# Graph attention on one core: unrolled TensorE program, mask loads per tile, second edge pass from one tensor

**Profiler page.** How to read it: one execution, slowest core, us unless ns; L and a number is a source line. 1 busy time by engine, 2 the same in 40 slices (tenths; PEclk the granted TensorE clock), 3 DMA queues, 4 the chain that set the end, 5 groups by cost and what they waited for, 6 DMA issues and landing times.

```text
span 1456.5 us, 73059 instructions
## 1 busy us (share of the span) xinstructions
PE 1231.1 (85%) x33312; PEld 1188.1 (82%) x33312; DVE 1343.0 (92%) x2155; ACT 1252.1 (86%) x1393; POOL 478.7 (33%) x325
## 2 busy tenths in 40 slices
PE   5699969989799897999889896998869899887980
PEld 4699969988698897989878886988868899887980
DVE  2698999999999999999999999999998989999986
ACT  2999998999799996999979998799968989888940
POOL 1003233432333432243243334244231342334332
PEclk9799989999899998999999999999999999989995
DMA  9634275574648554575736637566554755537151
GB/s 152 106 75 81 49 105 98 101 144 68 84 105 131 106 95 64 97 127 97 119 76 111 113 78 103 105 107 126 76 79 97 121 95 79 87 75 133 47 89 59
DMA packets 112274, 140.51 MB, mean 96 GB/s; under 512 B 5264, under 2 KB 102672, under 8 KB 111952
## 3 DMA queue, kind: packets, MB, share of 16 engines
q0 software_dynamic: 66032, 66.07, 40.6%
q1 hardware_dynamic: 44960, 67.84, 14.2%
q10 hardware_dynamic: 960, 1.70, 0.4%
HBM read 219.09 MB, written 17.17 MB: 162 GB/s over the span
## 4 chain that ended last, share of the span: by engine, by line
PE 52%; DVE 20%; issue 14%; ACT 8%; DMA 3%; POOL 2%; DVEq 0%; SPq 0%; ACTq 0%; POOLq 0%
PE acc L753 45%; ACT s L427 7%; PE hp L735 6%; DVE gn L515 4%; DVE gn L510 4%; POOL s_head L344 1%; DMA att<-scratch_beta 1%; DVE vh L649 1%; DVE v L642 1%; DVE met_adj L523 1%; DVE s_head L582 1%; DVE att L656 1%; POOL r_head L347 1%; DVE bn_row L627 1%; DVE att L568 1%
## 5 line engine op out<-in xcount | busy, mean ns | idle before, releaser
L753 PEld LDWEIGHTS acc<-vh,gn 128*128 128x128 fp8e4 x32768 | 1100.5, 99 | 205.0 <-issue 186.8
L753 PE MATMUL acc<-vh,gn 128*128 128x65 f16 x32768 | 1116.3, 196 | 174.9 <-issue 142.5
L427 ACT ACTIVATE s<-sbc,lc 128x1024 int8<-128x1024 f32 x1024 | 1084.7, 1144 | 26.6 <-DVE gn L510 20.5
L510 DVE TENSOR_TENSOR gn<-s,m 128x2048 uint16<-128x2048 uint16 x256 | 311.3, 1216 | 5.1 <-ACT s L427 4.2
L515 DVE TENSOR_TENSOR gn<-gn,m 128x2048 uint16<-128x2048 uint16 x256 | 312.3, 1220 | 2.4
L338 POOL TENSOR_SCALAR m_head<-s_head 128x8 f32<-128x8 f32 x64 | 13.3, 208 | 824.2 <-DVE s_head L573 824.2
L344 POOL TENSOR_SCALAR s_head<-s_head 128x8 f32<-128x8 f32 x64 | 173.3, 2708 | 27.2 <-DVE s_head L582 27.2
L347 POOL TENSOR_TENSOR r_head<-s_head,exponent 128x8 f32<-128x8 f32 x64 | 144.1, 2252 | 5.3
L735 PE MATMUL hp<-wa,xT 128*128 128x264 f32 x448 | 128.2, 408 | 4.8 <-issue 2.6
L393 ACT ACTIVATE hs<-hp 128x264 f32<-128x264 f32 x128 | 49.4, 386 | 86.5 <-PE hp L735 85.9
L649 DVE TENSOR_TENSOR vh<-v,vh 128x520 f16<-128x520 f32 x128 | 83.5, 693 | 27.0 <-ACT vh L436 27.0
(11 more groups left out here) (56 smaller groups left out, 590.2 us busy)
## 6 DMA issues: line engine op xcount, KB each, us to landing
m<-in_adjT POOLq DMA_DIRECT2D x64, 512.0 KB, 13.0
sbc<-scratch_rows SPq DMA_DIRECT2D x64, 512.0 KB, 5.3
out<-att SPq DMA_DIRECT2D x16, 1024.0 KB, 5.4
att<-in_x POOLq DMA_DIRECT2D x15, 1024.0 KB, 10.2
att<-scratch_beta POOLq DMA_DIRECT2D x15, 1024.0 KB, 9.8
xT<-in_xT SPq DMA_DIRECT2D x56, 256.0 KB, 3.4
gn<-in_xT ACTq DMA_DIRECT2D x3, 512.0 KB, 5.7
m<-in_x SPq DMA_DIRECT2D x1, 1024.0 KB, 7.9
```

The costliest lines, as they stand in the source:

```text
L427: ins = act.activation(s8[:, n % S_SLOTS, j, :], sbc[:, k % SBC_SLOTS, :], ACT.Sign, bias=nd, scale=-1.0)
L510: dve.tensor_tensor(u16(gn[:, n % GN_SLOTS, 0, :, :]), u16(s8[:, n % S_SLOTS, :, :]), u16(mask_of(n)), ALU.bitwise_and).then_inc(and_made, 1)
L753: ins = pe.matmul(out[:, f * E1:(f + 1) * E1], mask, vh[:, h, j, f, part, :], start=(j == 0 and it % 3 == 0 and f == 0 and part == 0), sto ...
```

**Timings so far.**

| | before |
|---|---|
| median of 3 runs | 1456.01 us (1447.11 to 1465.63) |
| profiled execution, its own time | 1458.26 us |
| span of that execution | 1456.5 us |
| busy, PE / PEld | 1231.1 us (85%) / 1188.1 us (82%) |
| busy, DVE / ACT / POOL | 1343.0 us (92%) / 1252.1 us (86%) / 478.7 us (33%) |
| chain that ended last | PE 52%, DVE 20%, issue 14%, ACT 8% |
| mask load, 512 KB, issue to landing | 13.0 us |
| addition of x / of beta, 1024 KB, issue to landing | 10.2 us / 9.8 us |

**Task.**

```python
h = einsum('bnd,hde->bhne', x, W)                      # 4 heads, 64 wide
e_src, e_dst = h @ a_src[0], h @ a_dst[0]              # one number per node and head
weight = leaky_relu(e_src[i] + e_dst[j], 0.01)         # where adj[i, j] == 1
attention = softmax(where(adj == 0, -1e9, weight), axis=j)
dst = attention @ h + bias
out = relu(dst) + h
out = (out - mean) / sqrt(var + 1e-6) * ln_gamma + ln_beta   # per node and head
result = layernorm(x + concat_heads(out))              # per node, eps 1e-5
```

**Modification.** TensorE's hardware loop becomes a Python loop, so that its program is laid out for all eight graphs; the steps of a semaphore that only served the loop go away. The sign activation (Sign) becomes Identity with a scale of 2^124 and a bias made by three small VectorE operations for each half (`nb`), so that its bytes saturate to 0x7F or 0x80. The mask bytes are turned from 0x38 to 0xC0 in place by a further VectorE operation per mask chunk (`check_mask`, now done ahead of the quads that use it), and the AND of the first pass then leaves 0x40 or 0x80. The second pass takes 0x40 from 0x80 with one tensor as its source, where it took two tensors before. Mask loads are issued per tile (four of 128 KB in place of one of 512 KB), and the additions of x and beta to the result by DMA in two halves each.

```diff
@@ TensorE
-                    pe.wait_ge(u_made, b * UB + u + FIRST - 1)
+                    if b * UB + u >= 2:
+                        pe.wait_ge(u_made, b * UB + u - 1)
...
-                        stand(pe)
                         quad(u, c)
...
-            with pe.Fori(0, B - 1) as b:
-                batch(b, True)
-            batch(B - 1, False)
+            for b in range(B):
+                batch(b, b + 1 < B)
@@ ScalarE, signs
-                    nd = lc[:, b % 2, c // 2, H + h, (c % 2) * JQ + j:(c % 2) * JQ + j + 1]
-                    ins = act.activation(s8[:, n % S_SLOTS, j, :], sbc[:, k % SBC_SLOTS, :], ACT.Sign,
-                                         bias=nd, scale=-1.0)
+                    odd = nb[:, b % 2, c // 2, h, (c % 2) * JQ + j:(c % 2) * JQ + j + 1]
+                    ins = act.activation(s8[:, n % S_SLOTS, j, :], sbc[:, k % SBC_SLOTS, :], ACT.Identity,
+                                         bias=odd, scale=SIGN_SCALE)
@@ VectorE, make_logits
+                odd = nb[:, b % 2, q, :, :]
+                dve.tensor_scalar(odd.bitcast(I32), dst[:, H:2 * H, :].bitcast(I32), -2, None, ALU.bitwise_and)\
+                    .then_inc(nb_step, 1)
+                dve.wait_ge(nb_step, 2 * r + 1)
+                dve.tensor_scalar(odd, odd, ZERO_STEP, -SIGN_SCALE, ALU.subtract, ALU.mult).then_inc(nb_step, 1)
+                dve.wait_ge(nb_step, 2 * r + 2)
+                dve.tensor_scalar(odd.bitcast(I32), odd.bitcast(I32), 1, None, ALU.bitwise_or).then_inc(nb_made, 1)
@@ VectorE, keep_signs, other_signs, check_mask
-                    dve.wait_ge(m_in[r % 2][c], (r // 2 + 1) * 16)
+                    dve.wait_ge(m_spread, 4 * r + c + 1)
...
-                dve.tensor_tensor(u16(gn[:, n % GN_SLOTS, 1, :, :]), u16(gn[:, n % GN_SLOTS, 0, :, :]),
-                                  u16(mask_of(n)), ALU.bitwise_xor).then_inc(xor_made, 1)
+                dve.tensor_scalar(u16(gn[:, n % GN_SLOTS, 1, :, :]), u16(gn[:, n % GN_SLOTS, 0, :, :]),
+                                  0x8080, 1, ALU.bitwise_and, ALU.logical_shift_right).then_inc(xor_made, 1)
...
-                dve.wait_ge(m_in[r % 2][c], (r // 2 + 1) * 16)
+                dve.wait_ge(m_in[r % 2][c], (r // 2 + 1) * 16 * JQ)
                 dve.wait_ge(*((m_checked, k) if k else (m_zeroed, 1)))
                 dve.tensor_tensor(u16(met_adj[:]), u16(met_adj[:]), bits, ALU.bitwise_or).then_inc(m_checked, 1)
+                dve.wait_ge(m_checked, k + 1)
+                dve.tensor_scalar(bits, bits, 0x3030, 2, ALU.bitwise_and, ALU.logical_shift_left).then_inc(m_spread, 1)
@@ VectorE, order of the steps
+                if n < H:
+                    check_mask(n)
                 if n < NQ:
                     keep_signs(n)
...
-                if c == 1 and k < U:
-                    check_mask(k)
+                if c == 2 and k + H - 1 < U and k > 0:
+                    check_mask(k + H - 1)
@@ GpSimd
-                    pool.wait_ge(xor_made, 16 * (r - 2) + 12 + c + 1)
-                    pool.wait_ge(m_checked, 4 * (r - 2) + c + 1)
-                pool.dma_start(m8[:, r % 2, c * JQ:(c + 1) * JQ, :], adjT_d[r // 2, r % 2, c]).then_inc(m_in[r % 2][c], 16)
+                    pool.wait_ge(and_made, 16 * (r - 2) + 12 + c + 1)
+                pool.dma_start(m8[:, r % 2, c * JQ + t, :], adjT_d[r // 2, r % 2, c, :, t, :]).then_inc(m_in[r % 2][c], 16)
...
-                if c == 0 and k + 4 < U:
-                    load_mask(k // H + 1, k % H)
+                if k + 4 < U:
+                    load_mask(k // H + 1, k % H, c)
...
-                if n % 16 == 11 and 27 <= n < NQ + 11:
-                    add_x((n - 27) // 16)
-                if n % 16 == 14 and 30 <= n < NQ + 14:
-                    add_beta((n - 30) // 16)
+                if n % 16 in (11, 12) and 27 <= n < NQ + 11:
+                    add_x((n - 27) // 16, n % 16 - 11)
+                if n % 16 in (14, 15) and 30 <= n < NQ + 14:
+                    add_beta((n - 30) // 16, n % 16 - 14)
```

More of the change, by code:

```diff
@@ L31 @@
 ONE_BITS = 0x38
+SIGN_SCALE = 2.0 ** 124
+ZERO_STEP = 2.0 ** -60 * (1.0 + 2.0 ** -23)
 FIRST = 2
@@ L90, in main_path @@
         lc = sb("lc", [P, 2, 2, 2 * H, IT])
+        nb = sb("nb", [P, 2, 2, H, IT])
         er = sb("er", [P, 2, 3, 2, H, IT])
@@ L142, in main_path @@
         lc_made = sem("lc_made")
+        nb_step = sem("nb_step")
+        nb_made = sem("nb_made")
         sl_made = sem("sl_made")
@@ L151, in main_path @@
         m_checked = sem("m_checked")
+        m_spread = sem("m_spread")
         h_checked = sem("h_checked")
@@ L168, in main_path @@
         z_made = sem("z_made")
-        x_added = [sem(f"x_added{i}") for i in range(2)]
-        beta_added = [sem(f"beta_added{i}") for i in range(2)]
+        x_added = [[sem(f"x_added{i}_{j}") for j in range(2)] for i in range(2)]
+        beta_added = [[sem(f"beta_added{i}_{j}") for j in range(2)] for i in range(2)]
         o_made = sem("o_made")
@@ L187, in main_path @@
         viol_step_dve = sem("viol_step_dve")
-        stood = {e.engine: sem(f"stood_{n}") for n, e in (("pe", nc.tensor),)}
         block = ctx.enter_context(nc.Block())
@@ L217, in load_x0 @@
             eng.dma_start(x0[:, :, c * 4 * P:(c + 1) * 4 * P], src).then_inc(x0_in[c], 16)
-        def stand(eng):
-            eng.sem_inc(stood[eng.engine], 1)
         def builds(n):
@@ L263, in load_last @@
             def load_last():
-                sp.wait_ge(xor_made, NQ - 16)
-                sp.wait_ge(m_checked, U - H)
+                sp.wait_ge(and_made, NQ - 16)
                 sp.dma_start(xb, x_t[:, 2 * B - 1, :, :]).then_inc(xb_in, 16)
@@ L270, in store_out @@
                 sp.dma_start(out_t[:, r, :, :], att[:, r % 2, :, :]).then_inc(out_stored[r % 2], 16)
-            for first in (u_made,):
-                sp.sem_inc(first, FIRST)
             sp.dma_start(aT[:], io["aT"]).then_inc(a_in, 16)
@@ L312, in _, with load_mask, add_x, add_beta @@
         def _(pool):
-            def load_mask(r, c):
+            def load_mask(r, c, t):
                 if r >= 2:
-                    pool.wait_ge(xor_made, 16 * (r - 2) + 12 + c + 1)
-                    pool.wait_ge(m_checked, 4 * (r - 2) + c + 1)
-                pool.dma_start(m8[:, r % 2, c * JQ:(c + 1) * JQ, :], adjT_d[r // 2, r % 2, c]).then_inc(m_in[r % 2][c], 16)
-            def add_x(r):
+                    pool.wait_ge(and_made, 16 * (r - 2) + 12 + c + 1)
+                pool.dma_start(m8[:, r % 2, c * JQ + t, :], adjT_d[r // 2, r % 2, c, :, t, :]).then_inc(m_in[r % 2][c], 16)
+            def add_x(r, half):
                 pool.wait_ge(norm_step, 4 * r + 4)
-                pool.dma_start(att[:, r % 2, :, :], x_t[:, r, :, :], accum_op=ALU.add).then_inc(x_added[r % 2], 16)
-            def add_beta(r):
-                pool.wait_ge(x_added[r % 2], (r // 2 + 1) * 16)
+                its = slice(half * 4, half * 4 + 4)
+                pool.dma_start(att[:, r % 2, its, :], x_t[:, r, its, :], accum_op=ALU.add)\
+                    .then_inc(x_added[r % 2][half], 16)
+            def add_beta(r, half):
+                pool.wait_ge(x_added[r % 2][half], (r // 2 + 1) * 16)
                 if r == 0:
                     pool.wait_ge(beta_in, 16)
-                src = io["beta_rows"].unsqueeze(1).to_broadcast([P, IT, D])
-                pool.dma_start(att[:, r % 2, :, :], src, accum_op=ALU.add).then_inc(beta_added[r % 2], 16)
+                its = slice(half * 4, half * 4 + 4)
+                src = io["beta_rows"].unsqueeze(1).to_broadcast([P, IT // 2, D])
+                pool.dma_start(att[:, r % 2, its, :], src, accum_op=ALU.add).then_inc(beta_added[r % 2][half], 16)
             def beta_last():
@@ L359, in _ @@
             for c in range(4):
-                load_mask(0, c)
+                for t in range(JQ):
+                    load_mask(0, c, t)
             pool.wait_ge(consts_set, 3)
@@ L406, in exponentials @@
                     act.wait_ge(v32_made, (b - 1) * 16)
-                    act.wait_ge(u_made, FIRST + (b - 1) * UB)
+                    act.wait_ge(u_made, (b - 1) * UB)
                 logits = lc[:, b % 2, q, :, :]
@@ L423, in signs @@
                 if c % 2 == 0:
-                    act.wait_ge(lc_made, b * 2 + 1 + c // 2)
+                    act.wait_ge(nb_made, b * 2 + 1 + c // 2)
                 for j in range(ACT_SIGNS):
-                    nd = lc[:, b % 2, c // 2, H + h, (c % 2) * JQ + j:(c % 2) * JQ + j + 1]
-                    ins = act.activation(s8[:, n % S_SLOTS, j, :], sbc[:, k % SBC_SLOTS, :], ACT.Sign,
-                                         bias=nd, scale=-1.0)
+                    odd = nb[:, b % 2, c // 2, h, (c % 2) * JQ + j:(c % 2) * JQ + j + 1]
+                    ins = act.activation(s8[:, n % S_SLOTS, j, :], sbc[:, k % SBC_SLOTS, :], ACT.Identity,
+                                         bias=odd, scale=SIGN_SCALE)
                 ins.then_inc(s_act, 1)
@@ L528, in copy_rows @@
```

(9 more changed lines are left out.)

**After the run.** The kernel now needs 2.9% less time.

| | before | after |
|---|---|---|
| median | 1456.18 us (1447.11 to 1465.63, 4 runs) | 1414.01 us (1410.35 to 1417.99, 4 runs) |
| ratio | | 0.971 (95%: 0.964 to 0.978) |
| span of the profiled execution | 1456.5 us | 1411.0 us |
| busy, PE / DVE / ACT / POOL | 1231.1 / 1343.0 / 1252.1 / 478.7 us | 1223.6 / 1267.8 / 1249.4 / 493.4 us |
| chain that ended last | PE 52%, DVE 20%, issue 14%, ACT 8% | PE 83%, issue 10%, ACT 4%, DVE 1% |

The kernel is 42 us faster. VectorE lost 75 us of work and nearly all of its share of the chain, which is now TensorE's.

The account below looks back on a forecast made before the run. VectorE was taken to set the pace; relieved to about 154 us per graph, level with ScalarE, plus 8 us of waits, a graph takes 162, gaining 8 x 8 = 64 us: 1456 - 64 = 1392 us, range 1356 to 1434.

Parts of the forecast that it names:

- The price of the one-source pass: VectorE's second pass: 0.69 us per quad with one tensor source instead of 1.22 with two, 17 us less per graph.
- The slower case that the prediction named: Second pass stays at 1.22 us, mask turn adds about 11 us per graph with small operations: about 1530 us; slower: 0.09.
- VectorE sets the pace before: In the kernel before, VectorE is the fullest engine, busy 164.9 of a graph's 170 us, 5.15 us per quad.
- The loop's pauses: TensorE's pauses after its loop's turn, 2.9 + 3.7 + 1.9 = 8.5 us, should go, partly hidden by VectorE's lag.
- ScalarE and VectorE at 154 us as the next floor, plus 8 us of waits: Per graph: VectorE falls to about 154 us, level with ScalarE; 8 us of waits between coupled engines make 162.
- The ceiling that the forecast put on the gain: A graph cannot take less than about 154 us, so eight graphs gain at most some 100 us.
- Four times as many mask loads, "but has room": GpSimd issues four times as many mask loads but has room; no cost was given.

**Why the prediction held, and which of its steps did not.**

The forecast was 1392 us, from 1356 to 1434; measured were 1414 us. The main cause of the gain: two engines held the kernel before at almost the same time, TensorE through its hardware loop and VectorE through the two-source second pass, and the change relieves both. With whole mask loads and additions kept, removing the loop alone gave 1454 us, the one-source pass alone 1440, both together 1387, where the kernel before took 1456. The gains of 2 and 16 us do not add up to the 69 of the pair. The split of the mask loads into four then gave some 30 us back: 1387 to 1416 us with whole additions, 1384 to 1414 with halved ones.

- **The price of the one-source pass.** Forecast 0.69 us from a one-source operation over as many bytes (1024 elements of four bytes, where the new pass has 2048 of two); measured 0.705, and the mask turn 0.725. VectorE's work fell by 75 us; the forecast was 8 x 10.5 = 84. The Trainium skill, "VectorE: DVE Perf Modes", section "Side-by-side: where the cycles go for N=2048 bf16", gives 1224 ns and 693 ns for 2048 elements of 16 bits at its two- and fourfold rates; the 1220 and 705 ns of these traces agree. The slower case that the prediction named, the pass staying at 1.22 us, did not happen; its 1530 us does not follow from its own terms either (8 graphs with 10.8 us more each, on 1456, give 1542).
- **VectorE sets the pace before.** Half right. With the loop gone and the old pass kept, it did: 57% of the chain that ended last ran through VectorE, and the time stayed at 1454 us. But TensorE with its loop stood as close.
- **The loop's pauses.** Named, with 8.5 us a turn, and said to matter more once VectorE is quicker. With the loop put back the changed kernel took 1485 us, 71 more; with whole loads and additions the loop costs 53 (1387 to 1440). The mechanism was right. The size was misread: the first of the three pauses that were added up, 2.9 us, came 113 matmuls ahead of the turn and is of the kind that the kernel has without a loop too. The turn itself paused TensorE for 5.5 to 6.8 us in the kernel before, at six jumps back. The Trainium skill, "Runtime: NRT & Kernel Launch", section "Instruction fetch mechanics", says that a taken branch to a target outside the pages of the program at hand breaks the sequential prefetch and forces a fetch before the engine can go on; a pause of 5.35 us just behind a turn in the changed kernel with its loop, and none like it at that turn without it, agree.
- **ScalarE and VectorE at 154 us as the next floor, plus 8 us of waits.** This step failed, though the sum came out near. TensorE was put at 147.5 us of matmuls per graph, and its pauses away from the turn were left out. By the chain after, a graph is 32 quads at 4.08 us and 16 projections at 0.97 us, 146 us, and the pauses within quads come to 15 to 17 us more in each of the inner graphs. The lower clock level is the rest, some 5 us a graph by estimate (half of the 72 us at that level, over eight graphs): the inner graphs begin 165 to 169 us apart. With one matmul in eight left out of the changed kernel it went from 1414 to 1360 us; with 9.7 us per graph less on VectorE it stayed at 1413. The Trainium skill, in the same section on instruction fetch, calls the cost of each 16 KiB boundary mostly hidden; here the trace differs, with 120 us of pauses of which nearly every one ends after such a packet. The ceiling that the forecast put on the gain, some 100 us, does not follow from its own floor either (170 - 154 = 16 us, and 8 x 16 = 128).
- **Four times as many mask loads, "but has room".** This was the costly miss. It looked at GpSimd's busy time, and GpSimd was not what suffered. Putting whole mask loads back, and nothing else, brought 1384 us. TensorE's pauses for its program fall from 120.3 to 105.2 us, and its clock stands at the lower level for half as long. Late instruction packets go together with full DMA engines in the trace, and the same bytes in four pieces kept those engines busy for 648 us in place of 607. Why they do, and whether it is the size of the loads or how often they are issued, stays open.

With whole mask loads the forecast of 1392 us would have been 5 to 8 us off (1384 and 1387 measured), and by luck: the 8 us of waits that were guessed on top of 154 stood in for TensorE's own pauses and its lower clock.

**What to carry to other kernels.**

Where two engines are within a few per cent, test a relief of one together with a relief of the other: each alone showed little here (2 and 16 us), the pair 69. Count an engine's pauses that nothing explains as part of its work when its pace is forecast, and look for the packets of the instruction queue beside them. Splitting a load into smaller ones is not free even if the issuing engine has time: it cost about 30 us here. Ask what else is loaded by DMA while those transfers run, the program of a matmul-heavy engine included.

**What the runs showed of the hardware.**

- A stream of small matmuls uses up its program quickly: some 255 instructions, a 16 KB packet, in 4.1 us. A packet that came late left TensorE idle for up to 3.7 us, though its own transfer took no longer than the others'.
- The loss is paid twice. The granted clock fell to the lower level within such a pause or up to 1.5 us after one, at 20 of some 80 pauses. The same 32768 matmuls took 1094.1 us of busy time with 105.2 us of pauses and 1108.8 with 120.3.
- A jump back of TensorE's hardware loop cost it 5.5 to 6.8 us of pauses in the kernel before, and the fall out of the loop none.
- Loading the masks in 256 pieces of 128 KB in place of 64 of 512 KB, the same bytes and each piece landing sooner (7.6 us against 13.0), cost the kernel about 30 us.
